# Dispatch softmaxes on 32-column blocks with VectorE's 32x32 transposition, and the first expert's weights loaded in the last dispatch turn

## What was changed

The masked logits are kept as four 32x32 blocks on the diagonal (one for each 32 partitions) in place of a 128x128 matrix: VectorE adds the mask block by block, transposes them with its own 32x32 transposition, takes the maxima of both orientations in one reduction and subtracts them; ScalarE does one exponential of 128x256 elements in place of eight of 128x128 with their sums; VectorE sums, inverts and scales, writes the combine weights into the diagonal blocks of a matrix whose rest is zero, and transposes the dispatch weights into another. TensorE's transpositions `logits_T` and `disp_T` and ScalarE's copy of the second are gone. The buffer of the expert weights now lies over dispatch buffers that the last turn no longer uses, and the 12 transfers of the first expert's weights are issued there. The bias transposition at the start of the experts stage is made beside the first weight split. At the end of the experts stage, the store of the last expert but one is issued before the wait for the last load into the weight buffer.

```diff
+            raw1_landed = [sem(experts_ctx, f"raw1_landed{i}", 32) for i in range(PIECES)]
+            raw2_landed = [sem(experts_ctx, f"raw2_landed{i}", 16) for i in range(PIECES)]
             with ExitStack() as ctx:
-                dispatch(nc, ctx, sb, ps, sem, ident, nhalf, eps, f_w_slot2, yn_dram, comb_dram, ct_dram, slots2T)
-            raw = sb(experts_ctx, "expert_raw", [P, RAW])
+                raw = sb(ctx, "expert_raw", [P, RAW])
+            load_expert = expert_loads(raw[:], f_w1, f_w2, raw1_landed, raw2_landed)
             with ExitStack() as ctx:
-                experts(nc, ctx, sb, ps, sem, ident, slots2T, f_w1, f_b1, f_w2, f_b2, o_dram, res_dram, early,
-                        res_landed, raw[:], ct_dram, ct_landed)
+                dispatch(nc, ctx, sb, ps, sem, ident, nhalf, eps, f_w_slot2, yn_dram, comb_dram, ct_dram, slots2T,
+                         load_expert)
+            sb(experts_ctx, "expert_raw_place", [P, RAW])
+            with ExitStack() as ctx:
+                experts(nc, ctx, sb, ps, sem, ident, slots2T, f_b1, f_b2, o_dram, res_dram, early,
+                        res_landed, raw[:], ct_dram, ct_landed, load_expert, raw1_landed, raw2_landed)
...
+    Q = P // PAIR
+    quarters = [slice(q * PAIR, (q + 1) * PAIR) for q in range(Q)]
+    yn0, ynT0 = sb(ctx, "d_yn0", [P, NJ, D])[:], sb(ctx, "d_ynT0", [P, DC, NJ, P])
+    raw = [sb(ctx, f"ws_raw{i}", [P, DC, D]) for i in range(2)]
+    ws = [[sb(ctx, f"ws_{i}_{s}", [P, DC, D], F32R) for s in range(2)] for i in range(2)]
+    yn = [yn0, sb(ctx, "d_yn1", [P, NJ, D])[:],
+          slots2T[:, E1 - 1].rearrange("p c b s -> p (c b s)").rearrange("p (j d) -> p j d", d=D)]
+    ynT = [ynT0, sb(ctx, "d_ynT1", [P, DC, NJ, P])]
...
-    lm = [sb(ctx, f"d_lm{t}", [P, JT, P]) for t in range(HB)]
-    lg = [sb(ctx, f"d_lg{t}", [P, JT, 2, P]) for t in range(HB)]
+    lm = [sb(ctx, f"d_lm{t}", [P, 2, JT, PAIR]) for t in range(HB)]
+    lg = [sb(ctx, f"d_lg{t}", [P, 2, JT, PAIR]) for t in range(HB)]
+    comb = [sb(ctx, f"d_comb{t}", [P, JT, P]) for t in range(HB)]
     dT = [sb(ctx, f"d_dT{t}", [P, JT, P]) for t in range(HB)]
     ct = [sb(ctx, f"d_ct{t}", [P, JT, P]) for t in range(HB)]
     cb = [sb(ctx, f"d_cb{t}", [P, JT, P]) for t in range(HB)]
     mx = sb(ctx, "d_mx", [P, HB, 2, JT])
-    sm = sb(ctx, "d_sm", [P, HB, JT, 2])
-    rc = sb(ctx, "d_rc", [P, HB, JT, 2])
-    mask = sb(ctx, "d_mask", [P, P])
+    sm = sb(ctx, "d_sm", [P, HB, 2, JT])
+    rc = sb(ctx, "d_rc", [P, HB, 2, JT])
+    mask = sb(ctx, "d_mask", [P, PAIR])
+    wide = sb(ctx, "d_mask_wide", [P, P])
...
+            def load_first_expert():
+
+                load_up, load_down = load_expert
+                sp.wait_ge(o_full.sem, o_full.at(E1 - 2, NJ))
+                load_up(sp, 0, 0)
+                load_up(sp, 0, 1)
+                sp.wait_ge(wl.sem, wl.at(E1 - 1, 2 * E2))
+                sp.wait_ge(g_full.sem, g_full.at(E1 - 1, NV))
+                load_down(sp, 0, 0)
+                sp.wait_ge(l_full.sem, l_full.at(E1 - 2, HB))
+                load_up(sp, 0, 2)
+                load_up(sp, 0, 3)
+                for i in range(1, PIECES):
+                    load_down(sp, 0, i)
+
             def body(n, d, t):
                 R, O, T = n is not None, d is not None, t is not None
+                if O and not R: load_first_expert()
...
-            def logits_T(d, t):
+            def back(d, t):
                 if d is None:
                     return
-                pe.wait_ge(lm_ok.sem, lm_ok.at(d, t + 1))
-                for j in range(JT):
-                    mm = pe.transpose(l_bank[t][:, j * P:(j + 1) * P], lm[t][:, j, :], ident[:])
-                mm.then_inc(p_full.sem, 1)
-
-            def disp_T(d, t):
-                if d is None:
-                    return
-                pe.wait_ge(nm_ok.sem, nm_ok.at(d, t + 1))
+                pe.wait_ge(cb_landed[t].sem, cb_landed[t].at(d, 16 * JT))
+                pe.wait_ge(comb_ok.sem, comb_ok.at(d, Q * (t + 1)))
                 if t:
                     pe.wait_ge(ct_ok.sem, ct_ok.at(d, 1))
                 elif past(d, 1):
                     pe.wait_ge(ct_ok.sem, ct_ok.at(d - 1, HB))
                 for j in range(JT):
-                    mm = pe.transpose(w_bank[:, j * P:(j + 1) * P], lg[t][:, j, 1, :], ident[:])
-                mm.then_inc(w_full.sem, 1)
-
-            def back(d, t):
-                if d is None:
-                    return
-                pe.wait_ge(cb_landed[t].sem, cb_landed[t].at(d, 16 * JT))
-                pe.wait_ge(dT_ok.sem, dT_ok.at(d, t + 1))
-                for j in range(JT):
-                    mm = pe.matmul(w_bank[:, j * P:(j + 1) * P], lg[t][:, j, 0, :], cb[t][:, j, :], start=True, stop=True)
+                    mm = pe.matmul(w_bank[:, j * P:(j + 1) * P], comb[t][:, j, :], cb[t][:, j, :], start=True, stop=True)
...
-                logits(d, 0); route(n, 0); logits_T(d, 0); logits(d, 1); route(n, 1); logits_T(d, 1); route_T(n, 0)
-                route(n, 2); disp_T(d, 0); route_T(n, 1); route(n, 3); back(d, 0); rows(d, 0); rows(d, 1)
-                route_T(n, 2); route(n, 4); disp_T(d, 1); turn(t, 0); rows(d, 2); rows(d, 3); route_T(n, 3); turn(t, 1)
+                logits(d, 0); route(n, 0); logits(d, 1); route(n, 1); route_T(n, 0)
+                route(n, 2); route_T(n, 1); route(n, 3); back(d, 0); rows(d, 0); rows(d, 1)
+                route_T(n, 2); route(n, 4); turn(t, 0); rows(d, 2); rows(d, 3); route_T(n, 3); turn(t, 1)
...
-            def row_exps(d, t):
+            def exps(d, t):
                 if d is None:
                     return
-                act.wait_ge(mx_ok.sem, mx_ok.at(d, t + 1))
-                for j in range(JT):
-                    nc.scalar.activation(lg[t][:, j, 0, :], lm[t][:, j, :], ACT.Exp, bias=mx[:, t, 0, j:j + 1],
-                                         accum_out=sm[:, t, j, 0:1]).then_inc(ex_ok.sem, 1)
-
-            def col_exps(d, t):
-                if d is None:
-                    return
-                act.wait_ge(cmx_ok.sem, cmx_ok.at(d, t + 1))
-                for j in range(JT):
-                    nc.scalar.activation(lg[t][:, j, 1, :], l_bank[t][:, j * P:(j + 1) * P], ACT.Exp,
-                                         bias=mx[:, t, 1, j:j + 1], accum_out=sm[:, t, j, 1:2]).then_inc(cex_ok.sem, 1)
-
-            def disp_T(d, t):
-                if d is None:
-                    return
-                act.wait_ge(w_full.sem, w_full.at(d, t + 1))
-                nc.scalar.copy(dT[t][:].rearrange("p j q -> p (j q)"), w_bank[:]).then_inc(dT_ok.sem, 1)
+                act.wait_ge(sub_ok.sem, sub_ok.at(d, t + 1))
+                nc.scalar.activation(lg[t][:], lm[t][:], ACT.Exp).then_inc(ex_ok.sem, 1)
...
-                nc.vector.tensor_tensor(lm[t][:], l_bank[t][:].rearrange("p (j q) -> p j q", q=P),
-                                        mask[:].unsqueeze(1).broadcast_to([P, JT, P]), ALU.add).then_inc(lm_ok.sem, 1)
-                dve.wait_ge(lm_ok.sem, lm_ok.at(d, t + 1))
-                nc.vector.tensor_reduce(mx[:, t, 0, :], lm[t][:], X_AXIS, ALU.max, negate=True).then_inc(mx_ok.sem, 1)
-
-            def col_max(d, t):
-                if d is None:
-                    return
-                dve.wait_ge(p_full.sem, p_full.at(d, t + 1))
-                nc.vector.tensor_reduce(mx[:, t, 1, :], l_bank[t][:].rearrange("p (j q) -> p j q", q=P), X_AXIS,
-                                        ALU.max, negate=True).then_inc(cmx_ok.sem, 1)
+                for q in quarters:
+                    nc.vector.tensor_tensor(lm[t][q, 0], l_bank[t][q].rearrange("p (j q) -> p j q", q=P)[:, :, q],
+                                            mask[q].unsqueeze(1).broadcast_to([PAIR, JT, PAIR]), ALU.add
+                                            ).then_inc(lm_ok.sem, 1)
+                dve.wait_ge(lm_ok.sem, lm_ok.at(d, Q * (t + 1)))
+                nc.vector.transpose(lm[t][:, 1].rearrange("p j q -> p (j q)"), lm[t][:, 0].rearrange("p j q -> p (j q)")
+                                    ).then_inc(lmT_ok.sem, 1)
+                dve.wait_ge(lmT_ok.sem, lmT_ok.at(d, t + 1))
+                flat = lm[t][:].rearrange("p k j q -> p (k j) q")
+                peak = mx[:, t].rearrange("p k j -> p (k j)")
+                nc.vector.tensor_reduce(peak, flat, X_AXIS, ALU.max).then_inc(mx_ok.sem, 1)
+                dve.wait_ge(mx_ok.sem, mx_ok.at(d, t + 1))
+                nc.vector.tensor_tensor(flat, flat, peak.unsqueeze(2).broadcast_to([P, 2 * JT, PAIR]), ALU.subtract
+                                        ).then_inc(sub_ok.sem, 1)
 
             def norms(d, t):
                 if d is None:
                     return
-                dve.wait_ge(ex_ok.sem, ex_ok.at(d, JT * (t + 1)))
-                dve.wait_ge(cex_ok.sem, cex_ok.at(d, JT * (t + 1)))
-                nc.vector.reciprocal(rc[:, t].rearrange("p j k -> p (j k)"), sm[:, t].rearrange("p j k -> p (j k)")
```

(141 more changed lines are left out.)

## The program it belongs to

```python
# yn: 64 groups x 8 (k) x 16 slots (s) x 384; se2: 64 x 8 x 4 experts (e) x 4 slots (m) x 384
logits2 = jnp.einsum('bGksd,bGkemd->bGksem', yn, se2)
disp2 = jax.nn.softmax(logits2, axis=3)                                  # over the 16 slots s
comb2 = jax.nn.softmax(logits2.reshape(b, G, E1, S1, E2 * m), -1)        # over the 16 (e, m)
slots2 = jnp.einsum('bGksd,bGksem->bGkemd', yn, disp2)
u = jnp.einsum('bGkemd,kedh->bGkemh', slots2, w1) + b1[None, None, :, :, None, :]
v, gate = jnp.split(u, 2, axis=-1)
act = v * jax.nn.gelu(gate)
o = jnp.einsum('bGkemh,kehd->bGkemd', act, w2) + b2[None, None, :, :, None, :]
out2 = jnp.einsum('bGkpd,bGksp->bGksd', o.reshape(b, G, E1, E2 * m, d), comb2)
out = jnp.einsum('bGPd,bGgP->bGgd', out2.reshape(b, G, E1 * S1, d), comb1)
```

## The kernel as it stood

| what | value |
| --- | --- |
| time, median of 3 (lowest to highest) | 2988.2 us (2985.51 to 2989.6) |
| profiled execution: its time / its span | 2987.66 us / 2985.8 us |
| PE busy (matmul) / PEld busy (weight load) | 2844.6 us (95%) / 2737.2 us (92%) |
| DVE / ACT / POOL busy | 1851.6 (62%) / 1509.4 (51%) / 1498.7 us (50%) |
| 1817 to 2025 us (six steady turns of the dispatch), PE busy | 201.6 us of 208 |
| 2053 to 2075 us (last dispatch turn), PE busy | 17.25 us of 22, granted clock 0.81 |
| 2075 to 2093 us (start of the experts), PE busy | 7.39 us of 18, granted clock 0.62 |

### One profiled run, no edit

The page is one execution under the profiler, slowest core; times in us unless marked ns, Lnnn a source line. Parts: engine busy times, 40 slices in busy tenths (PEclk is TensorE's granted clock), DMA queues, the critical chain, the costliest instruction groups (busy, mean ns, idle before and its releaser), DMA issues. The chain is left out here.

```text
span 2985.8 us, 63193 instructions
## 1 busy us (share of the span) xinstructions
PE 2844.6 (95%) x21971; PEld 2737.2 (92%) x21971; DVE 1851.6 (62%) x3027; ACT 1509.4 (51%) x3989; POOL 1498.7 (50%) x1492
## 2 busy tenths in 40 slices
PE   5999999999999999999999948997999999999996
PEld 4999999999999999999999938997999999999993
DVE  3566566666656566565656535664677777777764
ACT  4555555455454545545455425665545545445540
POOL 4344443544435354443445434552677767777760
PEclk8999999999999999999999969998999999999999
DMA  4001010110101001010100134553666766666799
GB/s 147 19 27 47 26 47 25 35 39 26 47 26 47 25 32 42 26 47 26 47 25 28 35 106 116 150 149 94 207 210 204 213 213 204 207 213 204 253 316 343
DMA packets 276738, 320.70 MB, mean 107 GB/s; under 512 B 17304, under 2 KB 275608, under 8 KB 276504
## 3 DMA queue, kind: packets, MB, share of 16 engines
q1 hardware_dynamic: 267320, 307.17, 33.1%
q10 hardware_dynamic: 9344, 12.59, 1.1%
HBM read 260.97 MB, written 58.72 MB: 107 GB/s over the span
## 5 line engine op out<-in xcount | busy, mean ns | idle before, releaser
L1672 PE MATMUL u_bank<-x_in,x_w 128*128 128x256 f32 x4608 | 574.1, 283 | 5.7 <-DVE x_w L1766 5.7
L1672 PEld LDWEIGHTS u_bank<-x_in,x_w 128*128 128x128 f32 x4608 | 569.2, 192 | 5.8 <-issue 5.8
L1034 POOL TENSOR_TENSOR hT_lo<-h_tmp,hT_hi 128x512 fp32r<-128x512 f32 x192 | 251.8, 1312 | 432.5 <-DVE hT_hi L883 431.3
L1835 POOL TENSOR_TENSOR x_aT<-x_act,x_aT 128x512 fp32r<-128x512 f32 x128 | 299.4, 2339 | 182.0 <-ACT x_aT L1743 182.0
L365 PE MATMUL m_bank<-yT_hi,w_hi 128*128 128x256 f32 x1152 | 340.9, 296 | 0.7
L1734 ACT ACTIVATE x_gelu<-u_bank,x_b1T 128x256 f32<-128x256 f32 x256 | 121.9, 476 | 409.7 <-PE u_bank L1672 409.7
L1831 POOL TENSOR_TENSOR x_w<-expert_raw,x_w 128x768 fp32r<-128x768 f32 x128 | 274.0, 2141 | 104.0 <-DVE x_w L1774 104.0
L365 PE MATMUL m_bank<-yT_hi,w_lo 128*128 128x256 f32 x1152 | 322.8, 280 | 0.0
L365 PE MATMUL m_bank<-yT_lo,w_hi 128*128 128x256 f32 x1152 | 322.7, 280 | 0.0
L1684 PE MATMUL o_bank<-x_w,x_aT 128*128 128x384 f32 x1536 | 287.8, 335 | 1.8 <-POOL x_aT L1835 1.8
L1766 DVE TENSOR_TENSOR x_w<-expert_raw,x_w 128x1536 fp32r<-128x1536 f32 x128 | 225.7, 1764 | 99.5 <-ACT x_w L1717 99.5
(11 more groups left out here) (217 smaller groups left out, 6892.4 us busy)
## 6 DMA issues: line engine op xcount, KB each, us to landing
expert_raw<-in_L_ffn_w_dram SPq DMA_DIRECT2D x384, 384.0 KB, 4.7
ws_raw<-in_L_ffn_w_slot_dram SPq DMA_DIRECT2D x32, 576.0 KB, 6.7
x_in<-in_x_dram SPq DMA_DIRECT2D x32, 384.0 KB
x_res<-in_x_dram SPq DMA_DIRECT2D x32, 384.0 KB, 4.1
residual<-f_sb SPq DMA_DIRECT2D x32, 384.0 KB, 2.5
yn<-yn_sb SPq DMA_DIRECT2D x32, 384.0 KB, 2.5
expert_out<-x_o SPq DMA_DIRECT2D x64, 192.0 KB, 3.0
slots2T<-residual SPq DMA_DIRECT2D x8, 1536.0 KB, 12.3
```

What stands on the lines that cost most here:

```text
L1034: nc.gpsimd.tensor_tensor(hT[i % 3][1][:], h_tmp[i % 2][:], hT[i % 3][0][:].bitcast(F32), ALU.subtract).then_inc(hl.sem, 1)
L1672: mm = pe.matmul(u_bank[n % BANKS][:, g, :], w1s[i % 2][a][:, c, g, c2 * P:(c2 + 1) * P], xT[e % 2][b][:, c, :], start=c == 0 and j == 0, ...
L1835: nc.gpsimd.tensor_tensor(aTs[i % 2][1][:], aT[i % 2][:], aTs[i % 2][0][:].bitcast(F32), ALU.subtract).then_inc(al.sem, 1)
```

## A guess before measuring

The prediction took TensorE to bound the dispatch, as long as VectorE keeps up. Gains of 6 (steady turns), 4 (last turn), 6 (stage boundary) and 2 (buffers, clock) sum to 18 us, giving 2970 us, range 2960 to 2980.

## On the chip

Slower: a run takes 0.84% more time than it did.

| kernel | median (lowest to highest) | against the kernel before |
| --- | --- | --- |
| before | 2987.8 us (2985.51 to 2989.6), 4 runs | |
| changed | 3011.39 us (3008.58 to 3015.17), 4 runs | 1.0084, 95% interval 1.007 to 1.0098 |

The change makes the kernel 24 us slower; the prediction was 2970 us. The profiled execution of the changed kernel has a span (first to last instruction) of 3008.2 us, 22.4 us more than the 2985.8 us of before. The two traces place that difference. Each row runs to the next mark; the marks of a turn are VectorE's first mask addition in it.

What follows compares the result with a forecast made beforehand.

Steps and rivals of the forecast that it cites:

- TensorE sets the pace and what leaves its list is gained: Dispatch turns: PE busy 34.0 of 35 us; sixteen transpositions removed give 1.75 us a turn, 12 us over seven turns.
- VectorE's small passes cost 0.29 and 0.42 us, its turn grows from 24 to about 27 us, and it fits; half the gain is lost to hold-ups: Dispatch turns: a half's softmax grows from 3.4 to about 5 us on DVE; of 12 us gained, 6 stay.
- The last turn gets 4 us shorter: Last dispatch turn, nothing to hide behind: fewer exponentials and reads, one transposition and copy out of the chain; 4 us.
- The boundary to the experts gives 6 us, and fuller buffers 2: From last dispatch product to first expert product: 13.5 us loses 6; fuller buffers and shorter slow-clock stretch may give 2 more.
- The strongest way to the other side: Dispatch: dearer short DVE instructions ahead of PE's copies lengthen each turn 4 us or more; about 3000 us; slower chance 0.03.

## Looking back

### Why the prediction was wrong

The main cause of the slowdown is VectorE in the first 20 us of each dispatch turn, where its busy time rose from 13.6 to 18.4 us. The change put 4.2 us a turn more of short passes on it, GpSimd's subtractions stretch two kinds of them by another 2.1 us, and what TensorE waits for stands behind them in VectorE's list. In a steady turn TensorE's idle time rose from 1.00 to 6.17 us while its busy time fell by 1.50. Over the seven turns its idle time rose from 9.1 to 44.9 us and its busy time fell from 229.0 to 220.4, which makes +27.3 us. Three runs on the chip took the cause apart, each against 3011.39 us for the changed kernel:

- With nothing changed but the place of the maxima and reciprocals, PSUM in place of SBUF, so that GpSimd no longer stretched the multiplications, it took 2995.0 us.
- With nothing changed but one 0.69 us copy of VectorE's moved ahead of the second half's normalization, it took 2994.94 us. This move also cut the stretch by 0.6 us a turn, as the multiplication behind the copy then met GpSimd's subtraction later (a mean of 437 ns in place of 741).
- With the operands in PSUM and also the eight scalings a turn left out that write the combine weights (2.0 us of VectorE's busy time), it took 2982.75 us, and the turn fell from 37.6 to 34.2 us.

Whether the first two gains add up was not tried. They shrank the same waits, those for the transposed slot embeddings at the end of the turn (10.2 us from 1856 to 2046 us in the changed kernel, 2.4 with the operands in PSUM, next to none with the copy moved), so they need not add up. A share of each time is TensorE's clock, which no run held fixed: in both of these runs three of the first six turns had a granted clock of 0.95 and took about 1 us longer than those at 1.00 (36.8 against 35.9 with the copy moved), and in the third run all turns had 1.00.

Point by point:

- *TensorE sets the pace and what leaves its list is gained.* Right on the size: 1.50 us a turn of busy time left the list, 1.75 had been forecast. It did not become time, since TensorE waited instead.
- *VectorE's small passes cost 0.29 and 0.42 us, its turn grows from 24 to about 27 us, and it fits; half the gain is lost to hold-ups.* This is the step that failed. The durations were right (0.29 to 0.31 and 0.42 us), but the turn's busy time grew by 6.3 us, from 22.9 to 29.2. The sum was too small from the start: one half's softmax was put at about 5 us, while its own prices for the passes give 5.5, and the passes took 5.8 us in the first half of a turn (3.5 before). In the second half they took 7.9, as the estimate missed that GpSimd blocks passes with two operands in SBUF (0.29 us became 1.20). More weighty, it compared VectorE's total with the length of the turn. The load falls in the first 20 us, where VectorE was then busy for 18.4, and TensorE's hold-ups grew by 5.2 us a turn and not by 0.9.
- *The place of instructions in the lists.* The forecast did not look at the copy of the first combine product, moved behind the second normalization. A store and a weight load stand behind that copy, and in front of the weight load's cast ScalarE waited up to 2.4 us. Moving it back alone gave 16.5 us, a part of it by less stretch.
- *The last turn gets 4 us shorter.* It got 1.2 us shorter (18.98 to 17.75 us). TensorE stood 2.33 us for the same copy; with the copy moved ahead, the last turn took 16.2 us, 2.8 us less than before.
- *The boundary to the experts gives 6 us, and fuller buffers 2.* Nearly right. The gap fell by 5.1 us in the changed kernel and by 5.8 with the loads and buffers changed alone, where the whole took 2979.33 us against 2985.99 us. The experts stage gained another 0.7 us and not 2.
- *The strongest way to the other side* was named: turns longer by 4 us or more, ending at about 3000 us. The turns were 3.9 us longer on average (27.3 over seven), and the place ahead of what TensorE waits for was named too. The cost given, short instructions far dearer than estimated, held for only two of the eight new kinds of small pass. The chance of 0.03 for a slower kernel was much too low.

TensorE's idle time was put down to GpSimd's low parts for 2.1 us a turn in the changed kernel. With the cast that feeds them moved ahead on ScalarE, that wait vanished and the kernel took 3011.46 us: the wait went over to VectorE, and GpSimd's subtractions, now earlier, stretched VectorE's subtraction of the maxima (a mean of 1015 ns in place of 424). A wait that ends last at one point of a list is not the cause of the turn's length if another comes due just after it.

### What to carry to other kernels

Work taken off a full engine is a gain only if the engine that takes it has room at that moment of the turn: compare busy times within the stretch before the next hand-over, not over the whole turn. When an in-order list is rewritten, look at each short copy that frees a bank or starts a transfer; one copy of 0.69 us set behind 5 us of other work cost up to 16 us here. Where VectorE and GpSimd both work from SBUF, a small second operand can be moved to PSUM, which here was worth as much as the reordering (16.4 and 16.5 us).

### What the runs showed of the hardware

- VectorE's multiplications and subtractions with both operands in SBUF stretched while GpSimd subtracted 576 elements a partition, even where the second operand had only four or eight elements a partition, read over and over: 0.29 us became up to 1.20 us for the scaling of 128 elements and up to 1.48 us for one of 32 partitions. In the changed kernel's turn from 1893.25 us two such multiplications ended at 1907.71 and 1909.10 us, 0.1 to 0.2 us after GpSimd's subtractions did (1907.55 and 1908.96). VectorE's transpositions, with one operand, kept their 1.31 us for four beside GpSimd's next subtraction (1909.80 to 1911.33). With the small operand in PSUM the multiplications took 287 and 282 ns on average. The Trainium skill's page "SBUF — State Buffer", section "SBUF: two separate sides", says that a VectorE operation with two SBUF inputs and a GpSimd operation that reads SBUF contend for one pair of ports under an exclusive lock, held for a whole instruction by whichever starts first; the traces agree, as VectorE's two multiplications had started 0.37 and 0.11 us after GpSimd's subtractions. The longest single one:

```profile
1907.62 1.48 DVE L1505 TENSOR_TENSOR d_comb<-d_lg,d_rc 32x128 f32<-32x128 f32 x1
```

- A pass over 32 partitions costs as much as one over 128: the transposition of 128 elements a partition took 303 ns on 32 partitions and 313 ns on 128. The Trainium skill's page "VectorE: DVE Perf Modes", section "The three transpose paths", gives 311 ns for VectorE's transposition by 32x32 blocks of a 128x128 bf16 operand; the trace shows 313 ns for float32.
- Longer waits of TensorE were in places followed by a lower granted clock. With the cast moved ahead on ScalarE, TensorE stood 2.57 us before its instruction at 1913.55 us, and the granted clock from 1910 to 1920 us was 0.83; nine route products that take 1.81 us at full clock (2.4 GHz) took 2.98 us there, at a granted clock of 0.57, so mostly at 1.2 GHz. The lower clock did not set the length of the turn there: the first four turns took 38.06 to 38.11 us at 0.96, and the fifth 38.12 at 1.00.

```profile
1913.55 0.76 PE L1318 MATMUL d_s_bank<-ident,d_se 128*128 128x128 f32 x3 [2.57 <-DVE d_se L1460]
1914.10 0.85 PE L1290 MATMUL d_l_bank<-ident,d_yn 128*128 128x128 f32 x3
1914.60 2.98 PE L1305 MATMUL d_g_bank<-ws,mT 128*128 128x384 f32 x9
```

- With VectorE's copy of 0.69 us moved ahead instead, it did cost time: two turns with the same instructions, each with a wait of 2.12 us for GpSimd, took 36.82 us at a granted clock of 0.95 and 35.88 us at 1.00. Why the clock fell in one and not in the other stays open.

```profile
1853.49:1890.31 36.82, 33.05 (x234) 31.66 (x233) 29.00 (x58) 17.47 (x41) 17.55 (x25) 0.95 0.50 135
1890.31:1926.19 35.88, 31.66 (x234) 30.13 (x233) 28.89 (x58) 17.39 (x41) 17.57 (x25) 1.00 0.49 139
```
